# Layer 0 of a two-layer LoRA kernel on eight cores: its A and B rows fetched in one gather, and zero products placed among TensorE's waits

## The chip, the cores and the metric

One Trainium2 chip, eight cores. Every core runs the same program on its own 128 tokens. The metric is the device time of the slowest core, in microseconds. The cores share nothing but HBM, so the slowest core alone sets the time.

## What is computed

Each core has x of 128 tokens by 512, one adapter of 32 for layer 0 and one of 16 for layer 1. `A[idx]` is read from the inputs at run time.

```python
# layer 0: 512 -> 512, rank 16, with bias
x = x + (x @ W.T + b + (x @ A0[slot0]) @ B0[slot0] * 2.0)
# layer 1: 512 -> 1376 -> 512, rank 16 on all three products
gate = x @ W_gate.T + (x @ A_gate[slot1].T) @ B_gate[slot1].T * 0.5
up   = x @ W_up.T   + (x @ A_up[slot1].T)   @ B_up[slot1].T   * 0.5
act  = silu(gate) * up
x = x + act @ W_down.T + (act @ A_down[slot1].T) @ B_down[slot1].T * 0.5
```

## The kernel before

Every float32 product of weights is made of three float32r products: an operand is split into a rounded part `hi` and a rest `lo`, and hi·hi, lo·hi and hi·lo are summed in PSUM. ScalarE (ACT) rounds each weight piece to `w_hi` (`hi_piece`), VectorE (DVE) subtracts to get `w_lo` (`lo_piece`). TensorE (PE) then multiplies. All orders are written out by hand, engine by engine, with semaphores between them.

The stages that matter here, in PE's order:

- **Warm-up.** `WARM_UP` products of a zero tile with itself (128x512), which give nothing but activity.
- **x into PSUM.** Four transposes of `xT` put x itself in the two banks in which layer 0 accumulates (`l0[0]` and `l0[1]`, banks `gate1` and `up1`).
- **Layer 0.** W0 comes in four parts of 256 KB, (h, j): output half h, two of four K blocks j. `l0_hi(h, j)` is hi·hi and lo·hi of a part, `l0_lo(h, j)` the third product. Between them stand the product with A (`low`, four float32 products, which the profile shows as eight), scaled by DVE into `t0`, and `l0_lora(h)`, the product of `t0` with B and bias, which closes a half. `x1_transpose(h)` turns the finished half for layer 1.
- **Layer 1.** Twelve gate/up pieces (`gu_hi`, `gu_lo`: pieces 0 to 3 of 352 KB, 4 to 11 of 512 KB), then five of W_down, with the adapter's products between.

The queues: SyncE (SP) issues the index, the four parts of W0 (the last once `gathers_started` is 1), then all eighteen stream pieces back to back. ACT's queue issues x and the bias. GpSimd (POOL) makes six indirect gathers one after another, each of which raises `gathers_started` when its descriptors are out: A of layer 0 (128 rows of 256 bytes), B of layer 0 (16 rows of 2 KB), `t1`, two of `bgu`, `ad`. The rows are indexed by a small table `row_of` that DVE computes.

On PE the gather of A is waited for after `l0_lo(0, 0)`, that of B ahead of `l0_lora(0)`:

```python
l0_hi(0, 0)
l0_hi(0, 1)
l0_lo(0, 0)
eng.wait_ge(a0_in, 16)
...            # product with A
l0_lo(0, 1)
l0_hi(1, 0)
eng.wait_ge(b0_in, 16)
eng.wait_ge(t0_ok, 1)
l0_lora(0)
```

Of the kernel before, what the change touches and what calls it, by code (L numbers as in the profile page):

```python
# [13 lines left out]
P = 128  # L14
# [29 lines left out]
I_SLOT0, I_SLOT1, I_P, I_RANK, I_Q, I_GATE, I_UP, I_COLS = range(8)  # L44
R_A0, R_B0, R_1, R_2, R_COLS = range(5)

# [9 lines left out]
TOP = slice(F_LAST, F_LAST + Q)  # L56
WARM_UP = 7


def build():  # L60
# [11 lines left out]
    wd_last_d = dram("wd_last", [F_LAST, H])  # L72
    a0_d = dram("a0", [SLOTS0 * P, KT * RANK])
    b0_d = dram("b0", [SLOTS0 * RANK, H])
    t1_d = dram("t1", [SLOTS1 * Q, T1_COLS])
# [4 lines left out]
    with ExitStack() as ctx:  # L80
        def sb(name, shape, dt=F32):
            return ctx.enter_context(nc.sbuf_tensor(name, list(shape), dt))
# [14 lines left out]
        w0 = sb("w0_sb", [P, 2, KT, HALF])  # L97
        a0 = sb("a0_sb", [P, KT * RANK])

# [39 lines left out]
        x1T = [actT, down[0]]  # L139
        a1T = low  # L140
        agu_T = a1T[:, 0:KT * Q].rearrange("p (k r) -> p k r", k=KT)
# [5 lines left out]
        w_in = [sem(f"w_in{p}") for p in range(PIECES)]  # L147
        a0_in, b0_in, t1_in, bgu_in, ad_in = (sem(n) for n in ("a0_in", "b0_in", "t1_in", "bgu_in", "ad_in"))
        x0_hi_ok, x0_lo_ok, w0_hi_ok, w0_lo_ok = (sem(n) for n in ("x0_hi_ok", "x0_lo_ok", "w0_hi_ok", "w0_lo_ok"))
# [82 lines left out]
        with nc.Block() as block:  # L232

            @block.sync
            def _(sp):
                sp.dma_start(index[:, :], index_d).then_inc(index_in, 16)
                for h in range(2):
                    for j in range(2):
                        if (h, j) == (1, 1):
                            sp.wait_ge(gathers_started, 1)  # L240
                        sp.dma_start(w0[:, h, 2 * j:2 * j + 2, :], w0_d[h, j]).then_inc(w0_in[h][j], 16)
                for p in range(PIECES):
                    sp.dma_start(landing_view(p), dram_view(p)).then_inc(w_in[p], 16)

                sp.wait_ge(result_ok, 1)
                sp.dma_start(out_d[:, sides[0]], result[:, sides[0]]).then_inc(left_done, 16)
                sp.wait_ge(left_done, 16)

            @block.scalar
            def _(eng):  # L250
# [89 lines left out]
            def _(eng):  # L340
# [36 lines left out]
                eng.wait_ge(index_in, 16)  # L377
                for column, slot, within, per_slot in ((R_A0, I_SLOT0, I_P, P), (R_B0, I_SLOT0, I_RANK, RANK),
                                                       (R_1, I_SLOT1, I_Q, Q), (R_2, I_SLOT1, I_RANK, RANK)):
                    eng.scalar_tensor_tensor(  # L380
# [11 lines left out]
                w0_lo_part(1, 0)  # L392
                w0_lo_part(1, 1)
                eng.wait_ge(l0_ok, 1)
                eng.tensor_copy(x1[:, sides[0]], l0[0][:, 0:HALF]).then_inc(x1_left_ok, 1)
                lo_piece(0)
                x1_lo_half(0)
# [52 lines left out]
            def _(eng):  # L450
# [14 lines left out]

                gather(a0[:, :], a0_d, slice(0, P), R_A0, a0_in)
                gather(b0[0:RANK, :], b0_d, slice(0, RANK), R_B0, b0_in)
                gather(t1[TOP, :], t1_d, slice(0, Q), R_1, t1_in)
# [5 lines left out]
            def _(eng):  # L474

                eng.wait_ge(zeros_ok, 1)
                for _ in range(WARM_UP):
                    eng.matmul(down[0][:, :], zeros[:, 0:P], zeros[:, :], start=True, stop=True)  # L478

# [33 lines left out]
                eng.wait_ge(a0_in, 16)
                for k in range(KT):
                    last = eng.matmul(low[0:RANK, 0:TOK], a0[:, k * RANK:(k + 1) * RANK], xT[:, k],  # L515
                                      start=k == 0, stop=k == KT - 1)
                last.then_inc(t0_psum, 1)
                l0_lo(0, 1)
                l0_hi(1, 0)
                eng.wait_ge(bias_in, 16)  # L520
                eng.wait_ge(b0_in, 16)
                eng.wait_ge(t0_ok, 1)
                l0_lora(0)
                l0_lo(1, 0)
                l0_hi(1, 1)
                x1_transpose(0)
                l0_lo(1, 1)
                l0_lora(1)

                def gu_hi(p):  # L530
# [211 lines left out]
```

## Time and profile before

| | us |
|---|---|
| median of 3 runs | 56.77 (56.61 to 58.59) |
| the profiled execution | 57.3 |
| its slowest core, first to last instruction | 55.7 |
| its fastest cores | 49.3 |

The profiled execution is 1.6 us longer than its slowest core's span, which is what lies outside the instructions. Times in the rows below are microseconds from the start of a core's span. PE is TensorE's matmuls, PEld its weight loads; a group's "idle before" is the engine's idle time in front of it and what ended it. A granted clock of 1.00 is 2.4 GHz and 0.50 is 1.2 GHz. A core's clock record begins with its first change: ahead of that the rows say 1.00 whatever the clock was, and the length of a product tells it (a zero product of 512 columns takes 0.43 us at the low level, one of layer 1 0.235 us at the high one).

### The profile page before, as it was taken

How to read it: one execution, taken by the hardware profiler on the slowest of the kernel's cores; microseconds unless marked ns; L12 is line 12 of the kernel's file. 1: busy time of each engine (PE TensorE's matmuls, PEld its weight loads, DVE VectorE, ACT ScalarE, POOL GpSimd, SP SyncE). 2: the span in 40 equal slices, each digit the busy share in tenths (PEclk: the TensorE clock that was granted, in tenths of full speed). 3: DMA queues.
4: the chain of work that ended last, by engine and by line, in shares of the span. 5: the costliest groups of instructions: out<-in, count | busy, mean ns of one | idle time of the engine just before them, and what ended most of it. 6: DMA issues, size and time to landing. Idle time of an engine off the chain costs nothing.

```text
span 55.7 us, 812 instructions; the slowest of 8 cores (49.3 to 55.7 us)
## 1 busy us (share of the span) xinstructions
PE 47.1 (85%) x223; PEld 38.2 (69%) x223; DVE 30.3 (54%) x48; ACT 26.8 (48%) x39; POOL 6.3 (11%) x13
## 2 busy tenths in 40 slices
PE   0699661399999999999999777999999999999900
PEld 0577350258498597999987336877889999998600
DVE  1223460009182007896049999994999998702240
ACT  0464480045005406999603996958999904000000
POOL 2304876840000000000000000000000000000000
PEclk9999999555555555555899999999999999999999
DMA  0196978999999999999999999941000000000013
GB/s 0 46 310 157 253 66 254 217 244 275 293 279 265 382 394 376 294 347 376 320 266 344 341 370 342 338 135 62 0 0 0 0 0 0 0 12 0 0 61 127
DMA packets 4566, 10.52 MB, mean 189 GB/s; under 512 B 641, under 2 KB 897, under 8 KB 4562
## 3 DMA queue, kind: packets, MB, share of 16 engines
q1 hardware_dynamic: 4064, 9.64, 55.8%
q0 software_dynamic: 208, 0.43, 3.4%
q10 hardware_dynamic: 290, 0.40, 2.0%
q8 instruction: 2, 0.03, 0.3%
q14 instruction: 2, 0.02, 0.1%
HBM read 10.20 MB, written 0.26 MB: 188 GB/s over the span
## 4 chain that ended last, share of the span: by engine, by line
PE 69%; DMA 15%; DVE 5%; issue 4%; ACT 2%; ACTq 0%; DVEq 0%; POOLq 0%
DMA a_sb<-a,row_of 10%; PE gate L546 6%; PE gate L550 5%; PE up L561 5%; DMA index_sb<-index 5%; PE gate L561 5%; PE up L550 4%; PE up L546 4%; PE down_right L589 4%; PE down_left L587 3%; PE low L515 3%; DVE w_lo L344 2%; PE up L492 2%; PE up L495 2%; PE gate L495 2%
## 5 line engine op out<-in xcount | busy, mean ns | idle before, releaser
L344 DVE TENSOR_TENSOR w_lo<-raw_gu,w_hi 128x1024 fp32r<-128x1024 f32 (+1 forms) x12 | 12.9, 1106 | 0.0
L258 ACT ACTIVATE w_hi<-raw_gu 128x1024 fp32r<-128x1024 f32 (+1 forms) x12 | 11.2, 963 | 0.5 <-DMA raw_gu<-gu 0.4
L344 DVE TENSOR_TENSOR w_lo<-raw_wd,w_hi 128x1056 fp32r<-128x1056 f32 x4 | 5.0, 1250 | 0.0
L258 ACT ACTIVATE w_hi<-w_sb 128x512 fp32r<-128x512 f32 x4 | 2.5, 632 | 5.1 <-DMA w_sb<-w 5.0
L478 PE MATMUL down_left<-zeros 128*128 128x512 f32 x7 | 3.3, 647 | 1.9 <-DVE zeros L341 1.9
L546 PE MATMUL up<-w_hi,x_hi 128*128 128x512 f32 (+1 forms) x12 | 4.4, 451 | 0.4 <-ACT w_hi L258 0.4
L546 PE MATMUL gate<-w_hi,x_hi 128*128 128x512 f32 (+1 forms) x12 | 4.5, 462 | 0.0
L561 PE MATMUL up<-w_lo,x_hi 128*128 128x512 f32 (+1 forms) x12 | 3.8, 396 | 0.7 <-DVE w_lo L344 0.7
L561 PE MATMUL gate<-w_lo,x_hi 128*128 128x512 f32 (+1 forms) x12 | 4.3, 446 | 0.0
L258 ACT ACTIVATE w_hi<-raw_wd 128x1056 fp32r<-128x1056 f32 x4 | 4.3, 1108 | 0.0
L550 PE MATMUL up<-w_hi,x_lo 128*128 128x512 f32 (+1 forms) x12 | 4.2, 437 | 0.0
L550 PE MATMUL gate<-w_hi,x_lo 128*128 128x512 f32 (+1 forms) x12 | 4.1, 428 | 0.0
L478 PEld LDWEIGHTS down_left<-zeros 128*128 128x128 f32 x7 | 2.1, 324 | 2.3 <-issue 1.8
L515 PE MATMUL low<-xT_sb,a_sb 128*16 128x128 f32 x8 | 1.9, 411 | 2.0 <-DMA a_sb<-a,row_of 2.0
L546 PEld LDWEIGHTS up<-w_hi,x_hi 128*128 128x128 f32 x12 | 2.6, 236 | 1.1 <-issue 0.8
L561 PEld LDWEIGHTS up<-w_lo,x_hi 128*128 128x128 f32 x12 | 2.3, 209 | 1.5 <-issue 1.3
L344 DVE TENSOR_TENSOR w_lo<-w_sb,w_hi 128x512 fp32r<-128x512 f32 x4 | 2.7, 682 | 1.2 <-ACT w_hi L258 1.2
L550 PEld LDWEIGHTS up<-w_hi,x_lo 128*128 128x128 f32 x12 | 2.8, 236 | 0.4
L550 PEld LDWEIGHTS gate<-w_hi,x_lo 128*128 128x128 f32 x12 | 2.7, 235 | 0.3
L546 PEld LDWEIGHTS gate<-w_hi,x_hi 128*128 128x128 f32 x12 | 2.4, 229 | 0.8 <-issue 0.7
L561 PEld LDWEIGHTS gate<-w_lo,x_hi 128*128 128x128 f32 x12 | 2.6, 236 | 0.3
L515 PEld LDWEIGHTS low<-xT_sb,a_sb 128*16 128x16 f32 x8 | 1.0, 135 | 2.6 <-issue 2.2
(111 smaller groups left out, 88.5 us busy)
## 6 DMA issues: line engine op xcount, KB each, us to landing
raw_gu<-gu SPq DMA_DIRECT2D x8, 512.0 KB, 13.6
raw_wd<-wd SPq DMA_DIRECT2D x5, 512.0 KB, 16.6
raw_gu<-gu SPq DMA_DIRECT2D x4, 352.0 KB, 8.5
w_sb<-w SPq DMA_DIRECT2D x4, 256.0 KB, 5.0
xT_sb<-xT ACTq DMA_DIRECT2D x1, 256.0 KB, 3.2
t_sb<-wd_last SPq DMA_DIRECT2D x1, 192.0 KB, 12.4
out<-result SPq DMA_DIRECT2D x1, 128.0 KB, 1.8
out<-result ACTq DMA_DIRECT2D x1, 128.0 KB, 1.8
```

Source lines behind the costliest of these rows:

```text
L258: return eng.activation(out, in_, ACT.Copy, scale=scale)
L344: return eng.tensor_tensor(out, whole, f32(hi), ALU.subtract)
L478: eng.matmul(down[0][:, :], zeros[:, 0:P], zeros[:, :], start=True, stop=True)
L492: eng.matmul(l0[h][:, 0:HALF], x0_hi[:, k], w0_part(w_lo, h)[:, k, :], start=False, stop=False)
L495: eng.matmul(l0[h][:, 0:HALF], t0[0:RANK + 1, :], b0[:, sides[h]], start=False, stop=True).then_inc(l0_ok, 1)
L515: last = eng.matmul(low[0:RANK, 0:TOK], a0[:, k * RANK:(k + 1) * RANK], xT[:, k], start=k == 0, stop=k == KT - 1)
L546: eng.matmul(out, x1_hi[:, 2 * j + i], slot[:, i, :], start=j == 0 and i == 0, stop=False)
L550: eng.matmul(out, x1_lo[:, 2 * j + i], slot[:, i, :], start=False, stop=False)
L561: last = eng.matmul((gate, up)[s][c % 2][:, 0:cols], x1_hi[:, 2 * j + i], slot[:, i, :], start=False, stop=p == 3 and i == 1)
L587: eng.matmul(down[0][:, 0:HALF], part[:, act_slot(t), :], slot[:, i, 0:HALF], start=p == N_GU and i == 0 and part is act_hi, stop=False)
L589: eng.matmul(down[1][:, 0:HALF + RANK], part[:, act_slot(t), :], slot[:, i, HALF:WD_COLS], start=p == N_GU and i == 0 and part is act_hi, ...
```

## The change

A and B of layer 0 come in one gather. In HBM a row of the joint table `ab0` has, for each of 128 partitions, 64 numbers of A and 64 of B in column form (B transposed, K blocks side by side), 512 bytes. On the chip PE turns B's part back with four transposes into bank `gate0`, and ACT copies it to `b0` (`b0_ok`). That copy stands in ACT's queue between the second and the third part of W0.

`keep_busy(n)` issues n zero products into `down[1]`. There are eight in the warm-up (seven before), four after x's transposes, one after `l0_hi(0, 0)`, one before `l0_hi(1, 1)`, one after `l0_lora(1)` and one after `gu_lo(0)`.

PE waits for the gather right after `l0_hi(0, 0)` and one zero product; what stood ahead of that wait, `l0_hi(0, 1)` and `l0_lo(0, 0)`, now stands behind it. SP holds stream piece 2 until two gathers have started and piece 4 until four have. DVE takes the left half of x1 ahead of `w0_lo_part(1, 1)`.

```diff
-R_A0, R_B0, R_1, R_2, R_COLS = range(5)
+R_0, R_1, R_2, R_COLS = range(4)
-WARM_UP = 7
+WARM_UP = 8
...
                 for p in range(PIECES):
+                    if p in (2, 4):
+                        sp.wait_ge(gathers_started, p)
                     sp.dma_start(landing_view(p), dram_view(p)).then_inc(w_in[p], 16)
...
                     for j in range(2):
+                        if (h, j) == (1, 0):
+                            eng.wait_ge(b0T_psum, 1)
+                            round_to(b0[0:RANK, :], b0T[0:RANK, :]).then_inc(b0_ok, 1)
                         eng.wait_ge(w0_in[h][j], 16)
...
                 w0_lo_part(1, 0)
-                w0_lo_part(1, 1)
                 eng.wait_ge(l0_ok, 1)
                 eng.tensor_copy(x1[:, sides[0]], l0[0][:, 0:HALF]).then_inc(x1_left_ok, 1)
+                w0_lo_part(1, 1)
...
-                gather(a0[:, :], a0_d, slice(0, P), R_A0, a0_in)
-                gather(b0[0:RANK, :], b0_d, slice(0, RANK), R_B0, b0_in)
+                gather(ab0[:, :], ab0_d, slice(0, P), R_0, ab0_in)
...
+                def keep_busy(n):
+                    for _ in range(n):
+                        eng.matmul(down[1][:, :], zeros[:, 0:P], zeros[:, :], start=True, stop=True)
...
+                keep_busy(4)
                 l0_hi(0, 0)
+                keep_busy(1)
+                eng.wait_ge(ab0_in, 16)
+                for k in range(KT):
+                    last = eng.transpose(b0T[0:RANK, k * P:(k + 1) * P], ab0[:, (KT + k) * RANK:(KT + k + 1) * RANK],
+                                         ident[:, :])
+                last.then_inc(b0T_psum, 1)
+                for k in range(KT):
+                    last = eng.matmul(low[0:RANK, 0:TOK], ab0[:, k * RANK:(k + 1) * RANK], xT[:, k],
+                                      start=k == 0, stop=k == KT - 1)
+                last.then_inc(t0_psum, 1)
```

PE's queue from x's transposes to the first product with B, before; A is `a_sb`, B is `b_sb`, parts of W0 are `w_hi` and `w_lo`:

```order
2 L508 MATMUL gate<-ident_sb,xT_sb 128x128 x2
3 L508 MATMUL up<-ident_sb,xT_sb 128x128 x2
4 L484 MATMUL gate<-w_hi,act_hi 128x256 x2
5 L487 MATMUL gate<-w_hi,act_lo 128x256 x2
6 L484 MATMUL gate<-w_hi,act_hi 128x256 x2
7 L487 MATMUL gate<-w_hi,act_lo 128x256 x2
8 L492 MATMUL gate<-w_lo,act_hi 128x256 x2
9 L515 MATMUL low<-xT_sb,a_sb 16x128 x4
10 L492 MATMUL gate<-w_lo,act_hi 128x256 x2
11 L484 MATMUL up<-w_hi,act_hi 128x256 x2
12 L487 MATMUL up<-w_hi,act_lo 128x256 x2
13 L495 MATMUL gate<-b_sb,t 128x256
```

The same place after (`ab_sb` is the joint tile, L524 turns B, L528 is the product with A):

```order
2 L517 MATMUL gate<-ident_sb,xT_sb 128x128 x2
3 L517 MATMUL up<-ident_sb,xT_sb 128x128 x2
4 L484 MATMUL down_right<-zeros 128x512 x4
5 L493 MATMUL gate<-w_hi,act_hi 128x256 x2
6 L496 MATMUL gate<-w_hi,act_lo 128x256 x2
7 L484 MATMUL down_right<-zeros 128x512
8 L524 MATMUL gate<-ident_sb,ab_sb 16x128 x4
9 L528 MATMUL low<-xT_sb,ab_sb 16x128 x4
10 L493 MATMUL gate<-w_hi,act_hi 128x256 x2
11 L496 MATMUL gate<-w_hi,act_lo 128x256 x2
12 L501 MATMUL gate<-w_lo,act_hi 128x256 x4
13 L504 MATMUL gate<-b_sb,t 128x256
```

The products of part (0, 1) and the first `l0_lo` moved from ahead of the gather's wait to behind it, four transposes joined them there, and five zero products stand in front.

ACT's queue at the same place, after, with the semaphores that each waits for; before, the row of `b_sb` was not there:

```order
5 L262 ACTIVATE w_hi<-w_sb 128x512 [waits w0_in0_0]
6 L262 ACTIVATE w_hi<-w_sb 128x512 [waits w0_in0_1]
7 L262 ACTIVATE b_sb<-gate 16x512 [waits b0T_psum]
8 L262 ACTIVATE w_hi<-w_sb 128x512 [waits w0_in1_0]
9 L262 ACTIVATE w_hi<-w_sb 128x512 [waits w0_in1_1]
10 L262 ACTIVATE w_hi<-raw_gu 128x704 [waits w_in0]
```

So the last two parts of W0 and every later piece on ACT now stand behind the gather as well.

## Rows read from the trace of the kernel before

**Rows 1.** The page: the span, and PE's granted clock in 40 slices of it.
```profile
span 55.7 us, 812 instructions; the slowest of 8 cores (49.3 to 55.7 us)
...
PEclk9999999555555555555899999999999999999999
```

**Rows 2.** The view of cores: span and mean granted clock of each.
```profile
core 2: 49.3 us, clock 1.000
core 3: 54.9 us, clock 0.868
...
core 5: 49.3 us, clock 0.965
...
core 7: 55.7 us, clock 0.847
```

**Rows 3.** Core 7 by stretches: busy time of each engine, granted clock, DMA share, GB/s.
```profile
7.00:9.00 2.00, 1.19 (x9) 0.81 (x7) 0.89 (x2) 1.17 (x2) 1.46 (x3) 1.00 0.75 115
9.00:11.00 2.00, 0.37 (x2) 0.28 (x3) 0.00 (x0) 0.00 (x0) 1.46 (x3) 0.71 0.98 238
```

**Rows 4.** The products with A on cores 7, 3 and 2 (timeline, with the wait ahead).
```profile
10.63 1.86 PE L515 MATMUL low<-xT_sb,a_sb 128*16 128x128 f32 x8 [2.02 <-DMA a_sb<-a,row_of]
```
```profile
9.72 1.86 PE L515 MATMUL low<-xT_sb,a_sb 128*16 128x128 f32 x8 [1.10 <-DMA a_sb<-a,row_of]
```
```profile
9.21 1.05 PE L515 MATMUL low<-xT_sb,a_sb 128*16 128x128 f32 x8
```

**Rows 5.** Core 4 (clock falls after the wait for B), then core 3 (regained, lost again), by stretches.
```profile
11.00:13.00 2.00, 0.63 (x4) 0.29 (x2) 0.97 (x2) 0.97 (x2) 0.85 (x1) 1.00 0.95 297
13.00:15.00 2.00, 2.00 (x11) 1.86 (x10) 1.22 (x2) 0.00 (x0) 0.00 (x0) 0.62 1.02 290
```
```profile
10.00:13.00 3.00, 3.00 (x14) 2.12 (x12) 0.00 (x0) 1.42 (x2) 1.33 (x2) 0.50 1.00 270
13.00:16.00 3.00, 1.98 (x12) 1.38 (x12) 2.24 (x5) 0.00 (x0) 0.00 (x0) 0.98 1.00 258
16.00:20.00 4.00, 4.00 (x17) 2.77 (x15) 0.97 (x3) 2.11 (x5) 0.00 (x0) 0.56 1.01 321
```

**Rows 6.** The first layer 1 product on cores 7 and 2 (timeline).
```profile
18.73 0.96 PE L546 MATMUL gate<-w_hi,x_hi 128*128 128x352 f32 x2
```
```profile
15.15 0.59 PE L546 MATMUL gate<-w_hi,x_hi 128*128 128x352 f32 x2
```

**Rows 7.** PE's last wait of layer 1's first part, core 7, then core 2.
```profile
33.73 0.70 PE L561 MATMUL up<-w_lo,x_hi 128*128 128x512 f32 x2 [0.69 <-DVE w_lo L344]
```
```profile
27.22 0.71 PE L561 MATMUL up<-w_lo,x_hi 128*128 128x512 f32 x2 [0.56 <-DVE w_lo L344]
```

**Rows 8.** Who waited on core 2, 15 to 50 us: what ACT waited for.
```profile
ACT w_hi L258 <- DMA raw_gu<-gu: 1.1, 2, 0.8
```

**Rows 9.** Chain of core 7: start, length, what; four kinds of layer 0's work.
```profile
13.22 0.43 PE up L484 x2
...
14.08 1.15 PE gate L495 x2
...
16.80 0.43 PE actT L502 x2
```

**Rows 10.** Timeline of core 7: warm-up, second part of W0, stream pieces issued.
```profile
1.88 3.32 PE L478 MATMUL down_left<-zeros 128*128 128x512 f32 x7 [1.88 <-DVE zeros L341]
6.54 8.30 SPq L243 DMA_DIRECT2D raw_gu<-gu  x12
8.62 0.87 POOL L460 DMA_INDIRECT bgu_sb<-bgu,row_of  x1 [0.27 <-issue]
11.94 0.63 ACT L258 ACTIVATE w_hi<-w_sb 128x512 fp32r<-128x512 f32 x1 [3.68 <-DMA w_sb<-w]
```

**Rows 11.** DMAs of core 7: median us from issue to landing.
```profile
a_sb<-a,row_of POOLq DMA_INDIRECT x1, 5.6
b_sb<-b,row_of POOLq DMA_INDIRECT x1, 6.8
```

More of the change, by code:

```diff
@@ L72, in build @@
     wd_last_d = dram("wd_last", [F_LAST, H])
[L73 to L74 removed]
+    ab0_d = dram("ab0", [SLOTS0 * P, 2 * KT * RANK])
     t1_d = dram("t1", [SLOTS1 * Q, T1_COLS])
@@ L97, in build @@
         w0 = sb("w0_sb", [P, 2, KT, HALF])
-        a0 = sb("a0_sb", [P, KT * RANK])
+        ab0 = sb("ab0_sb", [P, 2 * KT * RANK])
         b0 = sb("b0_sb", [RANK + 1, H])
@@ L139, in build @@
         x1T = [actT, down[0]]
-        a1T = low
+        b0T, a1T = gate[0], low
         agu_T = a1T[:, 0:KT * Q].rearrange("p (k r) -> p k r", k=KT)
@@ L147, in build @@
         w_in = [sem(f"w_in{p}") for p in range(PIECES)]
-        a0_in, b0_in, t1_in, bgu_in, ad_in = (sem(n) for n in ("a0_in", "b0_in", "t1_in", "bgu_in", "ad_in"))
+        ab0_in, t1_in, bgu_in, ad_in = (sem(n) for n in ("ab0_in", "t1_in", "bgu_in", "ad_in"))
+        b0T_psum, b0_ok = sem("b0T_psum"), sem("b0_ok")
         x0_hi_ok, x0_lo_ok, w0_hi_ok, w0_lo_ok = (sem(n) for n in ("x0_hi_ok", "x0_lo_ok", "w0_hi_ok", "w0_lo_ok"))
@@ L377, in _ @@
                 eng.wait_ge(index_in, 16)
-                for column, slot, within, per_slot in ((R_A0, I_SLOT0, I_P, P), (R_B0, I_SLOT0, I_RANK, RANK),
-                                                       (R_1, I_SLOT1, I_Q, Q), (R_2, I_SLOT1, I_RANK, RANK)):
+                for column, slot, within, per_slot in ((R_0, I_SLOT0, I_P, P), (R_1, I_SLOT1, I_Q, Q), (R_2, I_SLOT1, I_RANK, RANK)):
                     eng.scalar_tensor_tensor(
@@ L474, in _ @@
             def _(eng):
+                def keep_busy(n):
+                    for _ in range(n):
+                        eng.matmul(down[1][:, :], zeros[:, 0:P], zeros[:, :], start=True, stop=True)
                 eng.wait_ge(zeros_ok, 1)
-                for _ in range(WARM_UP):
-                    eng.matmul(down[0][:, :], zeros[:, 0:P], zeros[:, :], start=True, stop=True)
+                keep_busy(WARM_UP)
                 def l0_hi(h, j):
@@ L509, in _ @@
                                is_transpose=True, start=k % 2 == 0, stop=False)
+                keep_busy(4)
                 l0_hi(0, 0)
+                keep_busy(1)
[8 more added lines that the diff above has]
+                last.then_inc(t0_psum, 1)
                 l0_hi(0, 1)
                 l0_lo(0, 0)
[L513 to L517, printed above, removed]
                 l0_lo(0, 1)
-                l0_hi(1, 0)
                 eng.wait_ge(bias_in, 16)
-                eng.wait_ge(b0_in, 16)
+                eng.wait_ge(b0_ok, 1)
                 eng.wait_ge(t0_ok, 1)
                 l0_lora(0)
+                l0_hi(1, 0)
+                x1_transpose(0)
                 l0_lo(1, 0)
+                keep_busy(1)
                 l0_hi(1, 1)
-                x1_transpose(0)
                 l0_lo(1, 1)
                 l0_lora(1)
+                keep_busy(1)
                 def gu_hi(p):
@@ L604, in _ @@
                 gu_lo(0)
+                keep_busy(1)
                 eng.wait_ge(t1_in, 16)
@@ L721 @@
         "wd_last": wd[(FT - 1) * P:],
-        "a0": tiles(np.asarray(L0_cond_lora_As)).reshape(SLOTS0 * P, KT * RANK),
-        "b0": np.asarray(L0_cond_lora_Bs).reshape(SLOTS0 * RANK, H),
+        "ab0": np.concatenate([tiles(np.asarray(L0_cond_lora_As)).reshape(SLOTS0, P, KT * RANK),
+                               tiles(np.asarray(L0_cond_lora_Bs).swapaxes(1, 2)).reshape(SLOTS0, P, KT * RANK)],
+                              -1).reshape(SLOTS0 * P, 2 * KT * RANK),
         "t1": np.concatenate([rows_gate, rows_up], 1).reshape(SLOTS1 * Q, T1_COLS),
```

## The prediction, made before the changed kernel ran

> **What bounds the kernel now.** I began with the view of cores, since eight cores with the same program should end together. They do not: the slowest ends at 55.7 us, cores 2 and 5 at 49.3, the four not shown at 52.8 to 54.6 [rows 1, 2]. The reader should see that the mean clock goes with it: 1.000 and 0.965 on the two fast ones, 0.847 on core 7. (Core 5's 0.965 of 49.3 us is 49.3 x 0.035 x 2 = 3.4 us at 1.2 GHz.) The page's clock row then says where core 7 lost its time: from the eighth slice to about the nineteenth, 9.8 to 26.9 us or so with slices of 1.4 us [rows 1].
>
> Next, what PE did before the clock fell, by stretches. On core 7 it was busy for 1.19 of 2 us and then for 0.37 of 2 [rows 3]; the idle time is the wait for A's gather, 2.02 us, which ended at 10.63 [rows 4]. The products behind it took 1.86 us, against 1.05 us on core 2, which was at the high level. Core 4 passed A in time, then was busy for only 0.63 of 2 us while it waited for B, and its clock fell in the next stretch [rows 5]. Core 3 lost the clock at A, had it back around 13 after 3.00 of 3 busy us, and lost it again after 1.98 of 3 busy us, in which it too waited ahead of B's product [rows 5]. So two gathers make two holes in PE's work, most cores fall into one of them, and the clock then stays low for 10 us and more although PE is fully busy.
>
> What that costs: layer 1 begins at 18.73 on core 7 and at 15.15 on core 2 [rows 6]. The last wait of layer 1's first part ends at 33.73 against 27.22 [rows 7]. Behind it both need 22.0 us (55.74 - 33.73, 49.25 - 27.22). The stream is not the bound of the slow core. On core 2 ACT waited 1.1 us for pieces in the same part [rows 8], so a core that comes to layer 1 a little later than 15.15 loses the first 1.1 us of that to nothing.
>
> **The change, part by part.**
>
> *Zero products ahead.* Seven took 3.32 us, modelled end included; 0.43 each at the low clock [rows 10]. Eight end at 1.88 + 3.42 = 5.3, x's four transposes (a pair is 0.43 [rows 9]) at 6.15, four more zero products between 7.0 and 7.9, `l0_hi(0, 0)` (0.86 low, 0.44 high) and one more at 7.7 to 9.1. PE is then busy without a break from 1.88. Before it was idle for part of that time, and not every core had the high clock by the A product. I expect all eight cores to get it by 8.5. Price on the path: nothing, because the gather lands later. If it landed at once, five products of 0.215 to 0.43 would be exposed, 1.1 to 2.1 us.
>
> *The joint gather.* GpSimd starts it when it started A's. A took 5.6 us to land on core 7 and B 6.8 [rows 11], both 32 KB; the joint one is 64 KB. The bounds are A's time unchanged and A's plus the difference, 0 to 1.2 us; less than zero is not to be had, since nothing ahead of it in the queues changes. I take 0.1, near the lower end, as A's packets are as many as before and B's was longer because it started behind the stream. It thus lands at about 8.6 on an early core, 9.8 on one like core 3, 10.6 on core 7 [rows 4]. The Trainium skill, "DMA: Bandwidth & Descriptors", section "Anatomy of one DMA — SWDGE (gpsimd) path", gives such a DMA a fixed 2.0 us and a part by bytes; an estimate from its 436 GB/s is 0.08 us for 32 KB more. Here the rows show 5.6 us for A, so most of the time is neither, and by the page's figure the sum would be what it is by mine.
>
> *The wait for B goes.* B needs no landing of its own. It costs four transposes (0.86 low, 0.5 high, bounded by the pairs of rows 9) and ACT's copy, bounded by 0.63, its time for a part of W0 [rows 10]. The copy is ready 1.3 us after landing, its product stands 2.7 us behind it on PE, so it is covered by the A products and the parts of W0.
>
> *Two groups moved behind the A wait.* `l0_hi(0, 1)` and `l0_lo(0, 0)`, 0.86 + 0.43 low, used to fill the time of the gather. PE's work from landing to layer 1 at 1.2 GHz: transposes 0.86, A 1.86, four `l0_hi` groups less the first 3 x 0.86, four `l0_lo` 4 x 0.43, two LoRA products 2 x 1.15, x1 transposes 0.43, zero products 2 x 0.43: 10.6 us, against 8.1 on core 7 before (18.73 - 10.63). At 2.4 GHz it is about 5.7 us: A 1.05, the others half, a little for short products.
>
> *ACT and DVE.* ACT's last two parts of W0 now queue behind landing + 0.7 + 0.6: on core 7 its last part would be done at 13.3 instead of 12.6 (11.94 + 0.63 [rows 10]), and piece 0 at 14.1. PE asks for them at 15 and 16.3. Nothing. DVE takes the half of x1 0.7 us sooner, which is what lets `x1_transpose(0)` stand one place earlier.
>
> *SP's holds.* Piece 2 waits for the second gather, which takes B's place. The fourth place is 8.62, the places are 0.27 + 0.87 apart [rows 10], so the second is issued by 6.34 + 0.87 = 7.2; SP comes to piece 2 about a microsecond after piece 0's 6.54. Piece 4 waits for the fourth, 8.62 + 0.87 = 9.5, a microsecond later than before. Queued behind it are all later pieces, and ACT for them. By then 256 + 4 x 352 KB are in the queue, over 5 us at the 238 to 321 GB/s of these stretches [rows 3, 5], so the queue does not run dry. Nothing.
>
> *The sum.* Case by case, against core 2's frame (layer 1 at 15.15, end 49.25, 1.1 us of slack).
> A core that stays at the high level: gather at 8.6, PE idle for about 1 us, layer 1 at 14.5 to 15.5, end 49.3. Even landing at 10.6 gives 16.4, end 49.4.
> A core like core 3, idle from 7.9 to 9.8, loses the clock near 9.7 and works without a break from then on. It had the clock back at about 13 before, after 3.00 of 3 busy us [rows 5]. By 13.1 it has done 3.3 of its 10.6 us, the rest takes half: layer 1 at 16.9, end 49.25 + 1.75 - 1.1 = 49.9.
> A core like core 7 has its hole until 10.6, behind the fall. Core 5 too was at the low level for 3.4 us and came back; I give this core twice that, from 9.8 to 16.7. That makes 6.1 of the 10.6 us at the low level, the rest takes 2.3: layer 1 at 19.0, end 49.25 + 3.9 - 1.1 = 52.0.
> With the zero products behind `gu_lo(0)` and in layer 0, stretches such as core 3's 1.98 of 3 should not come back.
> The slowest of eight is one of the last two kinds in most executions. I take 50.7, between 49.9 and 52.0. With 1.6 us around the span: **52.3 us** against this execution's 57.3. The median of 56.77 is 0.5 below that execution, a scatter that I leave in the range.
>
> **The rivals.**
> *A: one core stays low anyway.* For: six of eight did, and cores stayed low through whole stretches of PE 2.00 of 2; one of eight is enough. Against: only one hole is left, ahead of it PE is denser, behind it are 6 to 10 us without a wait. Such a core does its 10.6 us at 1.2 GHz, lands in layer 1 two microseconds later than before, and perhaps regains the clock sooner, at 17 to 24. Its end is between 53 and 55.5, the time 54.6 to 57.1.
> *B: slower.* PE's hole of the A wait is now longer, because 1.3 us of products moved behind it. If the clock of a late core falls there and comes back as late as before, at 26.9, the core has 10.6 instead of 8.1 us of low-clock work ahead of layer 1. The lag of 2.5 us is worth half once the clock is back: 55.7 + 1.3 = 57.0, and 58.6 with the rest. It decides from a landing of about 10 us on any core and no return before some 24 us. Against: the dense work of core 3 brought the clock back.
> *C: the change doesn't hold the clock at all, but does no harm.* The gathers land no earlier, the same cores fall. Their layer 1 begins as before within a microsecond: 56 to 57.5.
> *D: SP's hold starves the stream.* If the queue ran dry for the microsecond by which piece 4 is held, all cores would be that much later: 49.3 + 1.0, plus 1.6, 52 to 53.5, inside the range. Against it stand the bytes in the queue.
>
> **How the numbers follow.** The forecast (50.8 to 54.0) has a chance of 0.58, A 0.22, B 0.07, C 0.08, D 0.05. The lowest time is 49.3 + 1.5 = 50.8. The range goes from 50.8 to 56.3: it leaves out B, most of C and the last quarter of A, together under 0.2. A measurement of this kernel tells no difference within 2%, which is 55.6 to 57.9. Faster: forecast and D whole, half of A and more, 0.76. Same: the rest of A, C, a little of B, 0.16. Slower 0.08.
>
> **What would show it.** Right: granted clock 0.95 or more on every core, at most one short low stretch from 9.7 on; zero products without a gap up to 7.9; the A products' wait of 1 to 2.7 us as PE's only long one before 20; no wait ahead of the first product with B; layer 1 between 14.5 and 19; ends of all cores within 3 us. Step by step wrong: a gather that lands later than 11 (the 0.1 us); a wait for `b0_ok` over 0.3 us (ACT's queue); DMA share below 0.9 at 9 to 14 us (the hold). The whole is wrong if a core still shows the low clock from about 10 to 24: then A or B holds, and which is told by the begin of its layer 1.

## The result, and the profile after

Changed kernel: 52.56, 53.13, 57.37 and 57.58 us, median **55.25 us**; before, beside it, 56.93 us (56.61 to 58.59). The ratio is **0.93, 95% interval [0.9149, 0.9452]**; it is formed without the disturbed executions of either kernel, so the two at 57 us are in the median but not in it. Run again beside two experiments, the changed kernel had a median of 53.70 us (51.88 to 57.09, seven executions) against 57.62, ratio 0.9131 [0.8976, 0.9285]. The eleven together have a median of 53.70 too, and three are above 57. The forecast was 52.3, and its own range 50.8 to 54.0: the median of the first four lies above that, inside rival A's 54.6 to 57.1, and the median of the eleven lies in it.

The profiled execution took 52.56 us, 1.56 of it outside the slowest span. First the view of cores, which answers [rows 2]:

```profile
core 1: 51.0 us, clock 1.000
core 2: 50.5 us, clock 1.000
core 3: 49.5 us, clock 1.000
...
core 5: 50.1 us, clock 0.998
...
core 7: 49.3 us, clock 0.997
```

and its page, for [rows 1]:

```profile
span 51.0 us, 839 instructions; the slowest of 8 cores (49.2 to 51.0 us)
...
PEclk9999999999999999999999999999999999999999
```

No slice is low and the eight ends lie within 1.8 us, where they were 6.4 apart. Core 7 by stretches, the first two against [rows 3] and the last two against core 3's in [rows 5]:

```profile
7.00:9.00 2.00, 2.00 (x11) 1.55 (x11) 1.05 (x2) 0.63 (x1) 1.46 (x3) 1.00 1.06 137
9.00:11.00 2.00, 2.00 (x17) 1.50 (x16) 0.52 (x2) 1.26 (x3) 1.36 (x2) 1.00 0.81 237
10.00:13.00 3.00, 2.99 (x20) 2.14 (x19) 1.71 (x4) 1.23 (x4) 0.63 (x1) 1.00 1.01 284
13.00:16.00 3.00, 3.00 (x21) 2.43 (x19) 1.42 (x3) 2.06 (x4) 0.00 (x0) 1.00 1.03 278
```

PE (the first pair) is busy throughout, where it was idle for 2.4 of 4 us, and the clock column stays at 1.00. The timeline of core 7 shows why: start, length, and in brackets the wait ahead.

```profile
1.88 3.75 PE L484 MATMUL down_right<-zeros 128*128 128x512 f32 x8 [1.88 <-DVE zeros L348]
...
6.13 2.05 PE L484 MATMUL down_right<-zeros 128*128 128x512 f32 x4
...
8.72 0.60 PE L524 MATMUL gate<-ident_sb,ab_sb 128*16 128x128 f32 x4
...
9.25 1.05 PE L528 MATMUL low<-xT_sb,ab_sb 128*16 128x128 f32 x8
9.42 0.59 ACT L262 ACTIVATE b_sb<-gate 16x512 f32<-16x512 f32 x1 [1.56 <-PE gate L524]
10.48 0.28 DVE L396 TENSOR_SCALAR t<-low 16x128 f32<-16x128 f32 x1 [1.83 <-PE low L528]
...
11.37 0.69 PE L504 MATMUL gate<-b_sb,t 17*128 17x256 f32 x2
...
15.21 0.49 PE L563 MATMUL gate<-w_hi,x_hi 128*128 128x352 f32 x2
```

Against [rows 4]: the product with A begins at 9.25, not 10.63, and takes 1.05 us, not 1.86. Against [rows 6]: layer 1 begins at 15.21, not 18.73. The joint gather of 64 KB landed in 3.5 us here, where 32 KB had taken 5.6 on this core [rows 11]:

```profile
ab_sb<-ab,row_of POOLq DMA_INDIRECT x1, 3.5
```

This core had luck with its gather: on the three others for which the view gives a time it was 4.2 to 4.6 us, and A's alone had taken 3.7 to 4.4 on cores 4 to 6. Core 1, the slowest, shows both things that can still go wrong:

```profile
10.00 0.60 PE L524 MATMUL gate<-ident_sb,ab_sb 128*16 128x128 f32 x4 [1.92 <-DMA ab_sb<-ab,row_of]
...
10.53 1.05 PE L528 MATMUL low<-xT_sb,ab_sb 128*16 128x128 f32 x8
...
13.17 0.28 DVE L396 TENSOR_SCALAR t<-low 16x128 f32<-16x128 f32 x1 [4.30 <-PE low L528]
...
13.59 0.67 PE L504 MATMUL gate<-b_sb,t 17*128 17x256 f32 x2 [0.87 <-DVE t L396]
```

PE's product with A ended at 10.53 + 1.05 = 11.58, yet DVE, idle for 4.30 us and waiting for just that, began its copy at 13.17. On core 7 the same handover took 10.48 - 10.30 = 0.18 us. The trace also holds the time of every semaphore update. DVE's copy waits for two: `ones_ok`, which GpSimd had raised at 1.85, and PE's `t0_psum`, which was raised at 13.00 on core 1, 1.43 us behind the modelled end of the product, and at 10.31 on core 7, 0.01 us behind it. So the signal came late, and not DVE. The extra 1.4 us opened an idle time of 0.87 us on PE ahead of the first product with B. That **second wait** is what most of the experiments turn on.

In the executions at 57 us one core of the first four ended at 55.8 or 56.0 us with a mean clock of 0.878, while the cores at a clock of 0.99 or more averaged 49.9 us. A clock of 0.878 over 56 us is 56 x 0.122 x 2 = 13.7 us at 1.2 GHz.

### The profile page after: what moved, and what is told of

Its sections match the earlier page's. It is cut to its first block, busy times and chain, and to the rows that moved or that the text cites. A ratio compares the mean times of both kernels' runs of the same rounds, so it can differ in the third digit from the quotient of the medians.

```text
span 51.0 us, 839 instructions; the slowest of 8 cores (49.2 to 51.0 us)
## 1 busy us (share of the span) xinstructions
PE 42.2 (83%) x236; PEld 34.1 (67%) x236; DVE 30.2 (59%) x47; ACT 27.2 (53%) x40; POOL 5.4 (11%) x12
## 4 chain that ended last, share of the span: by engine, by line
PE 63%; DMA 14%; DVE 10%; issue 7%; DVEq 0%; POOLq 0%
DMA ab_sb<-ab,row_of 7%; DMA index_sb<-index 7%; PE up L578 6%; DVE w_lo L351 5%; PE low L528 5%; PE gate L563 4%; PE gate L567 4%; PE down_right L606 4%; PE down_left L604 4%; PE up L563 3%; PE up L567 3%; PE gate L578 3%; PE actT L594 2%; PE down_left L613 2%; PE down_right L615 2%
## 5 line engine op out<-in xcount | busy, mean ns | idle before, releaser
L351 DVE TENSOR_TENSOR w_lo<-raw_gu,w_hi 128x1024 fp32r<-128x1024 f32 (+1 forms) x12 | 12.9, 1106 | 0.0
L484 PE MATMUL down_right<-zeros 128*128 128x512 f32 x16 | 6.4, 515 | 1.9 <-DVE zeros L348 1.9
L484 PEld LDWEIGHTS down_right<-zeros 128*128 128x128 f32 x16 | 3.9, 257 | 2.8 <-issue 2.2
L563 PE MATMUL up<-w_hi,x_hi 128*128 128x512 f32 (+1 forms) x12 | 3.7, 390 | 0.4 <-ACT w_hi L262 0.4
L563 PE MATMUL gate<-w_hi,x_hi 128*128 128x512 f32 (+1 forms) x12 | 3.7, 388 | 0.0
L578 PE MATMUL gate<-w_lo,x_hi 128*128 128x512 f32 (+1 forms) x12 | 3.6, 385 | 0.0
L567 PE MATMUL up<-w_hi,x_lo 128*128 128x512 f32 (+1 forms) x12 | 3.5, 375 | 0.0
L567 PE MATMUL gate<-w_hi,x_lo 128*128 128x512 f32 (+1 forms) x12 | 3.5, 371 | 0.0
L563 PEld LDWEIGHTS up<-w_hi,x_hi 128*128 128x128 f32 x12 | 2.0, 189 | 1.1 <-issue 0.8
L262 ACT ACTIVATE bgu_st<-bgu_sb 32x1376 fp32r<-32x1376 f32 x2 | 2.7, 1342 | 0.0
L262 ACT ACTIVATE act_hi<-actT 128x256 fp32r<-128x256 f32 (+1 forms) x3 | 1.4, 460 | 2.4 <-PE low L594 1.6
## 6 DMA issues: line engine op xcount, KB each, us to landing
raw_gu<-gu SPq DMA_DIRECT2D x8, 512.0 KB, 13.1
t_sb<-wd_last SPq DMA_DIRECT2D x1, 192.0 KB, 12.9
```

The lines of the kernel that those rows point to most:

```text
L262: return eng.activation(out, in_, ACT.Copy, scale=scale)
L351: return eng.tensor_tensor(out, whole, f32(hi), ALU.subtract)
L484: eng.matmul(down[1][:, :], zeros[:, 0:P], zeros[:, :], start=True, stop=True)
L563: eng.matmul(out, x1_hi[:, 2 * j + i], slot[:, i, :], start=j == 0 and i == 0, stop=False)
L567: eng.matmul(out, x1_lo[:, 2 * j + i], slot[:, i, :], start=False, stop=False)
L578: last = eng.matmul((gate, up)[s][c % 2][:, 0:cols], x1_hi[:, 2 * j + i], slot[:, i, :], start=False, stop=p == 3 and i == 1)
```

## The experiments

For each kernel I also counted, over all its executions, the cores with a mean clock under 0.95 (fallen for long: 0.93 is 7 us low, 0.88 over 13). The count misses a core that had never risen: its record begins with the rise, and its mean clock reads about 1.00. "First four" are cores 0 to 3, "last four" 4 to 7. The experiments were run in three sets, each on a chip of its own beside the kernel before: first no zero products, zero products alone, no holds and old place; then joint gather alone, joint gather second, six zeros and both waits filled; then second wait filled, stream held and the changed kernel again. With so few executions of each, medians of kernels whose ranges overlap are not told apart.

| kernel | median us (lowest to highest), n | fallen, first four | last four |
|---|---|---|---|
| before, three sets | 56.95, 57.18, 57.62; n 11 each | 85 of 132 | 49 of 132 |
| changed, both sets | 53.70 (51.88 to 57.58), 11 | 5 of 44 | 0 of 44 |
| no zero products | 54.55 (53.98 to 55.44), 6 | 5 of 24 | 9 of 24 |
| zero products alone | 58.76 (56.91 to 59.79), 8 | 25 of 32 | 10 of 32 |
| joint gather alone | 56.87 (53.01 to 58.31), 7 | 8 of 28 | 5 of 28 |
| no holds of the stream | 53.57 (52.03 to 56.70), 7 | 1 of 28 | 1 of 28 |
| two groups in their old place | 53.33 (52.18 to 56.42), 8 | 5 of 32 | 0 of 32 |
| joint gather second | 58.66 (57.26 to 60.88), 7 | 14 of 28 | 16 of 28 |
| six zeros at the gather | 52.37 (52.09 to 56.23), 6 | 1 of 24 | 0 of 24 |
| second wait filled | 52.32 (52.07 to 54.99), 7 | 0 of 28 | 0 of 28 |
| both waits filled, no holds | **52.19 (51.76 to 53.26), 6** | 0 of 24 | 0 of 24 |
| stream held for the copy of A's product | 54.81 (52.63 to 56.81), 4 | 1 of 16 | 0 of 16 |

### Zero products: taken out, and put in alone

```diff
-WARM_UP = 8
+WARM_UP = 7
-                keep_busy(4)      # and the four keep_busy(1) of layers 0 and 1
```

> The changed kernel with all zero products taken out again but for the seven of the warm-up; joint gather, order and holds stay. Theory one (the zero products ahead of the gather's wait hold TensorE's clock): several of eight cores show the low clock from about 10 to 24 us, the slowest ends at 54 to 57, time 56 to 58.5. Rival (it is enough that B's own wait is gone): at most one core falls, time as after, 52.5 to 53.5 in the undisturbed runs.

The median was 54.55 us. Timelines of two cores, the wait for the gather and the product behind it, first core 4, then core 5:

```profile
8.96 1.01 PE L522 MATMUL gate<-ident_sb,ab_sb 128*16 128x128 f32 x4 [2.04 <-DMA ab_sb<-ab,row_of]
9.90 1.89 PE L526 MATMUL low<-xT_sb,ab_sb 128*16 128x128 f32 x8
```
```profile
10.85 1.01 PE L522 MATMUL gate<-ident_sb,ab_sb 128*16 128x128 f32 x4 [3.38 <-DMA ab_sb<-ab,row_of]
11.79 1.89 PE L526 MATMUL low<-xT_sb,ab_sb 128*16 128x128 f32 x8
```

Both are at the low level (1.89 us, not 1.05), and both cores ended at 52.4. They differ in how they came there: core 5 had the high level and lost it, core 4 had not had it yet, and neither had cores 2 and 6, whose records begin with a rise at 14.5 us (core 4's at 18.1). In the kernel before core 1 is such a core: 54.6 us at a mean clock of 1.000, a product with A of 1.87 us, the first rise at 24.8. In the changed kernel's profile all eight products with A took 1.05 us. So the zeros do two things: every core has the high clock ahead of the gather, and fewer lose it (14 of 48 cores fell here, 5 of 88 with them). The median lies between the two that I had expected, and no execution exceeded 55.44.

> The kernel before with the zero products alone (eight in the warm-up, four behind x's transposes, one behind the first l0_hi, and the three later ones); two gathers, no holds, old order. Theory one alone would give 51 to 53.5: every core reaches the high clock and keeps it. If B's wait (1.2 to 1.6 us on four cores before) is a hole of its own, some cores fall at 13 to 14 us as cores 4 and 6 did, ends at 53, time 54.5 to 56.

The zeros put into the kernel before made it **slower**, 58.76 against 56.95 us, above both of my expectations. Core 3 of it, by stretches and then its timeline:

```profile
9.00:11.00 2.00, 1.87 (x14) 1.47 (x14) 0.00 (x0) 0.63 (x1) 1.46 (x3) 1.00 0.80 265
11.00:14.00 3.00, 0.06 (x1) 0.00 (x0) 0.16 (x1) 0.79 (x1) 0.55 (x1) 0.93 0.96 290
14.00:17.00 3.00, 2.73 (x8) 2.02 (x9) 2.54 (x5) 0.00 (x0) 0.00 (x0) 0.50 1.08 276
```
```profile
9.13 1.03 PE L520 MATMUL low<-xT_sb,a_sb 128*16 128x128 f32 x8
...
13.84 0.28 DVE L390 TENSOR_SCALAR t<-low 16x128 f32<-16x128 f32 x1 [5.69 <-remote]
...
14.27 1.19 PE L498 MATMUL gate<-b_sb,t 17*128 17x256 f32 x2 [3.20 <-DVE t L390]
```

Early work at the high clock makes the product with A earlier (end 10.16), but the copy still came at 13.84. PE idled for 3.20 us, the clock fell, and the core ended at 56.7. The zeros make PE faster up to a wait whose end they don't move. Why that costs time and does not only fail to save it shows against core 3 of the kernel before. By the clock records both were low for 13.7 us. Before, the first 3.4 of them, 9.7 to 13.1, lay ahead of that same wait, which then ended at 13.76, and the rest at 16.5 to 26.8; here all of them, 13.6 to 27.2, lay behind it, and the core ended 1.8 us later.

### The joint gather alone, and the joint gather second

Alone: the order, warm-up and SP queue of before, with the one gather, B's transposes and ACT's copy.

> The kernel before with the joint gather alone: B turned by PE and copied by ACT, but the old order of layer 0, seven zero products in the warm-up and no others, no holds. If the joint gather carries most of the gain: 54 to 55.5, between the kernel without zero products (54.55) and before (56.95). If it is worth nothing without the zero products: 56.5 to 58.

Its median was 56.87 against 57.18 us, no difference, although cores fell less than half as often as in the kernel before beside it (13 of 56 against 44 of 88) and the best executions came to 53.0. One fallen core of eight is enough. Its profile has one that fell at the second wait alone, core 3:

```profile
8.79 0.60 PE L522 MATMUL gate<-ident_sb,ab_sb 128*16 128x128 f32 x4
9.32 1.05 PE L526 MATMUL low<-xT_sb,ab_sb 128*16 128x128 f32 x8
...
12.50 0.28 DVE L394 TENSOR_SCALAR t<-low 16x128 f32<-16x128 f32 x1 [3.84 <-remote]
...
12.93 0.67 PE L502 MATMUL gate<-b_sb,t 17*128 17x256 f32 x2 [1.48 <-DVE t L394]
```
```profile
11.00:14.00 3.00, 1.52 (x10) 1.01 (x10) 1.50 (x4) 1.42 (x2) 0.00 (x0) 1.00 0.98 254
14.00:17.00 3.00, 3.00 (x12) 2.12 (x11) 1.54 (x3) 1.18 (x3) 0.00 (x0) 0.51 1.01 255
```

PE did not wait for the gather here (no wait stands in the first line), and the product with A ran at the high level and ended at 10.37. The copy came 2.13 us later, PE idled for 1.48 us, the clock fell at 14.0 and came back at 24.3, and the core ended at 53.4, 2.5 us behind the next one.

```diff
+                gather(t1[TOP, :], t1_d, slice(0, Q), R_1, t1_in)
                 gather(ab0[:, :], ab0_d, slice(0, P), R_0, ab0_in)
-                gather(t1[TOP, :], t1_d, slice(0, Q), R_1, t1_in)
```

> The changed kernel with the joint gather issued second on GpSimd, behind the one for layer 1, so that it lands about 1.1 us later (10.3 to 11 us) and PE's idle stretch grows from 0 to 2.5 to about 1.5 to 3.6 us on every core. Theory (the length of that idle stretch decides whether the clock falls): half or more of the core executions lose the clock at 8.5 to 11, median time 55.5 to 58. Whether the work behind it brings the clock back shows in the share: 0.96 to 0.93 if it does, 0.88 or less if not. Rival (the late signal behind A, not the gather, makes the falls): no more falls than before the move, times only 1.1 us longer, 53.7 to 54.7.

It took 58.66 us. Core 0 by stretches, then its timeline:

```profile
10.00:13.00 3.00, 0.00 (x0) 0.00 (x0) 0.00 (x0) 0.00 (x0) 1.43 (x2) 1.00 1.03 297
13.00:16.00 3.00, 2.60 (x12) 1.39 (x12) 0.00 (x0) 1.59 (x4) 0.00 (x0) 0.59 1.02 286
16.00:19.00 3.00, 2.99 (x16) 2.28 (x16) 1.49 (x4) 0.72 (x2) 0.00 (x0) 0.84 0.97 302
19.00:22.00 3.00, 3.00 (x18) 2.45 (x19) 1.55 (x3) 1.45 (x3) 0.00 (x0) 1.00 1.00 339
```
```profile
6.85 1.37 POOL L466 DMA_INDIRECT ab_sb<-ab,row_of  x1 [0.30 <-issue]
...
13.40 0.92 PE L524 MATMUL gate<-ident_sb,ab_sb 128*16 128x128 f32 x4 [5.15 <-DMA ab_sb<-ab,row_of]
...
16.31 0.28 DVE L396 TENSOR_SCALAR t<-low 16x128 f32<-16x128 f32 x1 [7.02 <-PE low L528]
```

On this core the gather was issued 2.6 us later than in the changed kernel (6.85, not 4.26) and PE's work on it began 4.0 us later (13.40, not 9.40), 6.5 us from the issue; over the eight cores it was 1.5 us later and 3.4. PE idled for 5.15 us and the clock fell on all eight cores. In this profile each got it back, core 0 at 16.94, during dense work; the handover to DVE took 0.18 us on every core; the products had ended at 13.9 us or later. So the change needs the gather as the first in its queue. It does not rest on that alone: the joint gather by itself brought nothing, the zeros by themselves a loss, and both with the new order 3.3 us and more. What the order is worth without the zeros no run took apart: no zero products (54.55) and joint gather alone (56.87) differ in it, in the holds and in DVE's order, and their executions overlap (53.98 to 55.44, 53.01 to 58.31). And a long hole need not mean a long low stretch: why some cores come back after some 3 us and others after 13 stays open.

### The holds of the stream

```diff
-                    if p in (2, 4):
-                        sp.wait_ge(gathers_started, p)
```

> The changed kernel without SP's two waits for started gathers. If the holds do nothing, as predicted: same within 1%, 52.3 to 53.3 when no core loses its clock. If they delay the stream: cores such as core 2 (50.5 us after, 49.3 before) come back to 49.3, time 51.2 to 52. If they speed the gather up: it lands 0.5 us or more later here and more cores lose the clock, 55 to 57.5.

53.57 us against 53.70 over the changed kernel's eleven executions; cores at a high clock averaged 49.9 us with and without. The holds are worth nothing that shows. The slowest execution here, 56.70, has its fallen core among the last four (core 5, 55.1 us at 0.903), where no late signal was seen: the late signal is not the only cause of a long fall.

### What stands at the gather's wait

```diff
                 l0_hi(0, 0)
                 keep_busy(1)
+                l0_hi(0, 1)       # moved from behind the product with A
+                l0_lo(0, 0)
                 eng.wait_ge(ab0_in, 16)
```

> The changed kernel with l0_hi(0, 1) and l0_lo(0, 0) ahead of the gather's wait again, where they fill 0.65 us of it; W0's second part was ready 0.3 to 3 us ahead of the gather on all eight cores after. Theory one: the longest idle stretch of PE shrinks from 2.5 to about 1.8 us, fewer executions in which one core stays low, layer 1 begins 0.6 us sooner, slowest core 50.3, time 51.9. Rival (the order by landing matters): W0's second part is late on some core and delays the adapter's product and ACT behind it, time 52.5 to 53.5.

53.33 us, and all five fallen cores were among the first four. Filling the first wait with real work leaves that other cause untouched, and takes the same work out of the second wait: PE idled there for 0.64, 1.40, 1.64 and 1.17 us on cores 0 to 3 of the profile. On cores 2 and 3, which had not waited for the gather, the clock fell behind it, at 12.9 and 13.8, for 3.4 us; on core 1, with 1.40, it held.

The changed kernel with `keep_busy(6)` in place of `keep_busy(1)` ahead of the gather's wait:

> The changed kernel with six zero products in place of one directly ahead of the gather's wait, 1.1 us more of PE at the high clock. Theory: the gather's idle stretch shrinks to below 1.4 us, no core of either die falls there; what falls are left come from the late signal on cores 0 to 3. Undisturbed cores end up to 0.6 us later where the gather was early. Time 52.8 to 53.6, executions at 56 to 57.5 half as frequent or gone. Rival (more zero products only add work): 53.5 to 54, falls as before.

52.37 us, but one execution at 56.23 with core 3 at a clock of 0.906. In the profile core 2's gather came so late that PE idled for 2.07 us, and here the clock held; the core ended at 52.0:

```profile
11.75 0.60 PE L524 MATMUL gate<-ident_sb,ab_sb 128*16 128x128 f32 x4 [2.07 <-DMA ab_sb<-ab,row_of]
```

### The second wait filled

```diff
                 l0_lo(0, 1)
+                l0_hi(1, 0)
+                l0_lo(1, 0)
+                keep_busy(1)
                 eng.wait_ge(bias_in, 16)
                 ...
                 l0_lora(0)
-                l0_hi(1, 0)
-                x1_transpose(0)
-                l0_lo(1, 0)
                 keep_busy(1)
                 l0_hi(1, 1)
+                x1_transpose(0)
```

with ACT's copy of B behind its third part of W0, and `w0_lo_part(1, 0)` ahead of DVE's copy of `t`.

> The changed kernel with only the wait ahead of the first product with B filled: the products of W0's third part (both forms) and one zero product stand between the product with A and that wait, and ACT rounds the third part ahead of B, DVE takes its difference ahead of its copy of the product with A. The holds of the stream and the single zero product at the gather's wait stay. If the cores of 0 to 3 fall because the signal of the product with A reaches DVE late, as the idle time in front of the first product with B says, no execution has a core under 0.95 there and the median is 52 to 53 us. If it is the wait for the gather (idle times of 1.9 to 2.5 us on cores 1, 5, 6) that makes them fall, one execution in two or three still has a stuck core of about 56 us of span, as the changed kernel has, and the median is 53 to 56 us.

52.32 us, and 0 of 28 cores of the first four fallen. The slowest execution, 54.99, has two of the first four low for 3.4 us each (cores 1 and 2, clock 0.967 and 0.968, 52.5 and 53.4 us). The late handovers were still there. Core 1, profiled:

```profile
9.34 1.05 PE L528 MATMUL low<-xT_sb,ab_sb 128*16 128x128 f32 x8
...
12.10 0.28 DVE L397 TENSOR_SCALAR t<-low 16x128 f32<-16x128 f32 x1 [2.04 <-remote]
...
12.52 0.67 PE L504 MATMUL gate<-b_sb,t 17*128 17x256 f32 x2
```

DVE began 1.71 us behind the product's end, and PE no longer waited (on core 3, with 2.15 us, it waited for 0.48). The gather's wait can still make a core fall: core 6 of this execution waited for 2.63 us, was at the low level from 11.82 to 15.24 and ended at 52.4.

```profile
10.41 0.60 PE L524 MATMUL gate<-ident_sb,ab_sb 128*16 128x128 f32 x4 [2.63 <-DMA ab_sb<-ab,row_of]
```

> The changed kernel itself once more, beside the other two. Its first four executions were at 52.56, 53.13, 57.37 and 57.58 us, so the median says little. If half of its executions have a stuck core, the median lies anywhere between 53 and 57.5 us and some are over 56; if the two at 57 were chance, nearly all lie between 52.3 and 54 us, level with the kernel without the holds.

Four of the changed kernel's eleven executions have a core of the first four under 0.95 (54.74, 57.09, 57.37, 57.58 us). Three of the eleven are at 57. So the two at 57 were not chance, nor as frequent as half.

### Both waits filled

The holds out, the edit above, and `l0_hi(0, 1)`, `l0_lo(0, 0)` and one more zero product ahead of the gather's wait; `l0_hi(1, 0)`, `l0_lo(1, 0)` and a zero ahead of the first product with B.

> A version built from what the first runs showed: no holds; W0's second part ahead of the gather's wait, the third part (hi and lo) between the product with A and the first product with B, a zero product in each place; ACT rounds the third part ahead of B's copy. Both waits of layer 0 are filled with work that has to be done anyway. Theory (two waits make the falls, the gather's and the late signal of the product with A on cores 0 to 3): fewer than 1 in 20 core executions below 0.95, layer 1 begins 0.5 to 1 us sooner, times 51.3 to 52.5 with few above 54. Rival (the falls come from something else, such as the density behind the waits): as the kernel without holds, median 53.6, one execution in three at 56.

52.19 us, no execution above 53.26: the lowest median and the narrowest range, though with six executions it is not told apart from 52.32 and 52.37. In the profiled execution the eight spans are 49.5 to 50.2 us. Core 3 of it shows that ACT is served as late as DVE. It copies `b_sb` when B's four transposes are done, which was at 9.73, and PE still waited for that copy, for 1.09 us, at the high clock:

```profile
9.13 0.60 PE L525 MATMUL gate<-ident_sb,ab_sb 128*16 128x128 f32 x4
...
12.32 0.59 ACT L260 ACTIVATE b_sb<-gate 16x512 f32<-16x512 f32 x1 [3.80 <-remote]
12.50 0.28 DVE L395 TENSOR_SCALAR t<-low 16x128 f32<-16x128 f32 x1 [3.14 <-remote]
...
13.16 0.67 PE L502 MATMUL gate<-b_sb,t 17*128 17x256 f32 x2 [1.09 <-ACT b_sb L260]
```

Taken together: among the changed kernel and the four variants that leave the second wait as it is (no holds, old place, six zeros, stream held), 13 of 144 cores of the first four fell, in 10 of 36 executions; in the two that fill it, 0 of 52, in none of 13. What goes are the long falls: short ones (0.95 to 0.97, some 3.4 us low) were 13 of the 144 and are 4 of the 52. With core 3 of the joint gather alone and core 3 of the zero products alone, which fell at this wait in a profile, this shows that the second wait can make the first four fall. That it made the changed kernel's own stuck cores fall is likely, but none of these was profiled, and the filled one's 0 of 28 against 5 of 44 is thin by itself.

### Is it the stream that delays the signal?

```diff
-                    if p in (2, 4):
-                        sp.wait_ge(gathers_started, p)
+                    if p == 2:
+                        sp.wait_ge(t0_ok, 1)
```

> The changed kernel with SP's holds replaced by one: pieces 2 and later of the stream are issued when DVE has copied the product with A (about 11.3 us, where they are now issued from about 8 us on). It asks what makes the signal of the product with A reach DVE up to 1.6 us late on cores 0 to 3. If it is the transfers of the stream that the four cores have under way together, the delay is 0.2 us on all eight cores here. If it has another cause, cores 0 to 3 show delays of 0.6 to 2 us again. The kernel itself loses by it: 2 to 3 us of transfers move back behind 11.3 us and the span of an undisturbed core goes from 49.9 to 51 to 53 us.

The delays on cores 0 to 3 were 0.26, 0.33, 1.14 and 0.21 us. Smaller than elsewhere on three cores, but their products ended later too (11.4 to 12.2), and core 2 still shows 1.14. Inconclusive, with the traffic at most part of the cause. The high-clock cores averaged 50.0 us, not 51 to 53, so most have more slack in the stream than I gave them, but not all. Core 3 of the profile came to layer 1 at 17.1 us, a little ahead of core 1 of the changed kernel, and ended at 52.8 at a clock of 1.000, where that one ended at 51.0; ACT had waited 3.1 us for stream pieces on it. Part of the 54.81 us is that.

## Why the prediction was right or wrong

**Right: the main mechanism.** Holes in PE's work made the clock fall, and one gather with denser work ahead of it makes fewer cores fall (5 of 88, where it was 134 of 264). In the profiled execution none did. That the second hole was B's gather holds for some of the cores only: ahead of the first product with B, PE of the kernel before waited for B's gather on cores 4 and 6 (1.37 and 1.22 us), but for DVE on cores 0 and 3. The joint gather was costed at A's time plus 0.1: PE's transposes of B began at 8.7 us (core 7) to 10.0 (core 1), where I had 8.6, 9.8 and 10.6 for three kinds of core.

**Missed: "no wait ahead of the first product with B".** I had the copy of B hidden by the products with A and the parts of W0, and it is; I did not look at the other input. The sign was in the trace of before: on core 3 DVE's copy came 2.18 us behind the product with A (the product being 9.72 + 1.86 [rows 4]), and it was DVE that PE waited for there, in rows that I had not shown:

```profile
13.76 0.28 DVE L390 TENSOR_SCALAR t<-low 16x128 f32<-16x128 f32 x1 [5.43 <-remote]
...
14.18 0.67 PE L495 MATMUL gate<-b_sb,t 17*128 17x256 f32 x2 [1.02 <-DVE t L390]
```

What the runs show in place of "no wait": 0.87 us on core 1 of the changed kernel, up to 1.00 when it was run again. I put core 3's idle time there [rows 5] down to B's gather.

**Rival A was real.** One stuck core at 53 to 55.5 us of span with a chance of 0.22: of the eleven executions three had it (55.5 to 56.0), one more a pair at 52.8 and 53.2. Its price was right to half a microsecond, its place most likely wrong: I had it at a late gather on any core, but the changed kernel's stuck ones are all among the first four, and there were none where the second wait was filled. The one stuck core of the last four, without the holds, says that something else can do it too, perhaps the gather's wait; it was not profiled. Together with the next point that is enough for the median's distance, 53.7 against 52.3.

**Mis-sized: the slack of 1.1 us.** I let a core that comes to layer 1 late lose the first 1.1 us of it to nothing [rows 8]. The four cores that came to it first, at 15.21 to 15.96 (7, 4, 0 and 3), ended at 49.2 to 49.5; core 2, at 15.75, ended at 50.5, which I can't explain and leave aside. Core 1 came at 17.41 and ended at 51.0: 2.26 us later than the 15.15 of the frame and 1.75 longer than its 49.25. The slack was 0.5 us. It was the same on three cores with a low stretch of 3.4 us behind them (cores 2 and 3 of the old place and core 6 of the second wait filled, at layer 1 at 17.60, 18.06 and 18.83, ends 51.2, 51.7 and 52.4), which also came later than my 16.9. So cores low for some 3.4 us (clock 0.95 to 0.97) ended at 51.9 on average (five of them in the changed kernel's runs), where the case of core 3 had 49.9; and the high-clock cores averaged 49.9, not 49.3 to 49.4. The core-7 kind, 52.0, was rather 53.0 (two cores).

**Mis-sized: 5.7 us of work at the high clock.** From the first transpose to layer 1 it was 15.21 - 8.72 = 6.5 us on core 7: a pair of `l0` products takes 0.24 us where I had 0.22, a LoRA pair 0.69 instead of half of 1.15, and a small wait ahead of x1's transposes, which need DVE's copy, adds 0.2.

**Zero products: "nothing" on the path** held in this kernel, where they bring about 0.9 us of median (54.55 against 53.70, in ranges that overlap). In the kernel before they cost 1.8 us: with the second wait's end fixed, they only lengthen it, and the low stretch comes behind it.

**Holds: "nothing"** held. Rival D (the stream starved) did not appear: DMA share 0.81 at 9 to 11 us on core 7, below the 0.9 that I had named as the sign against it, at no cost. That test was badly chosen. Rivals B and C did not occur.

## What to carry to other kernels

When a clock falls after a hole, list every input of the instruction that waits, not only the one the wait is credited to, and take the handover's length (end of the producer to start of the consumer) as a number of its own. Put real work of the next stage into each wait on another engine, and judge a filler by the wait behind it: filler ahead of a wait whose end is fixed makes the hole longer. And with eight cores, count fallen cores over all executions, and look at the length of a known product for those that never rose; the median of four said 55.25 where eleven say 53.70.

## What the runs showed of the hardware

**PE's signals can reach other engines late on cores 0 to 3.** From the modelled end of the product with A to the start of DVE's copy, us, profiled executions:

| | core 0 | 1 | 2 | 3 | 4 to 7 |
|---|---|---|---|---|---|
| before | 2.10 | 0.18 | 0.20 | 2.18 | 0.18 |
| zero products alone | 2.08 | 3.89 | 0.36 | 3.68 | 0.18 |
| changed | 0.65 | 1.59 | 0.18 | 0.85 | 0.18 |
| changed, again | 1.57 | 0.86 | 0.18 | 1.71 | 0.18 |
| second wait filled | 1.81 | 1.71 | 0.18 | 2.15 | 0.18 |
| joint gather second (product ends at 13.9 or later) | 0.18 | 0.18 | 0.18 | 0.18 | 0.18 |

The copies that were late by more than 0.5 us began between 10.9 and 13.9 us, whenever the product had ended; nothing of the kind was seen on cores 4 to 7. It is the semaphore update itself that is late: behind the modelled end of the product it is recorded 1.43 us later on core 1 of the changed kernel, 3.52 on core 3 of the zero products alone, 0.01 on core 7. In the same stretch there are few updates of any semaphore: from 11 to 13 us core 1 of the changed kernel has 5, DMA landings included, and cores 4 to 7 have 32 to 44 each; from 13 to 15 us it has 40 and they have 27 to 44. Some of these records can be missing from a trace, so this is a hint and no proof. The cause is open: no kernel took the other three cores' work away, and the one that moved the stream did not decide it.

**The clock column can mislead early on.** Core 4 without zeros, by stretches:

```profile
10.00:13.00 3.00, 3.00 (x14) 2.21 (x14) 0.88 (x2) 2.40 (x4) 0.39 (x1) 1.00 1.03 286
```

It reads 1.00 here, but the product with A inside it took 1.89 us. The first change on record for that core is the rise at 18.1; ahead of it the length of a known product is the safer reading.

**Bytes are not what an indirect gather costs here.** From issue to landing, over the cores for which the view gives a time: issued first, 32 KB took 3.7 to 5.6 us (cores 4 to 7, before) and 64 KB 3.5 to 4.6 (cores 2, 4, 5 and 7, changed); issued second, 32 KB took 5.5 to 6.8 (B, before) and 64 KB 6.3 to 7.0 (cores 4 to 7, joint gather second). The place in the queue makes 2 us and more, the double size nothing that stands out. The Trainium skill, "DMA: Bandwidth & Descriptors", section "Anatomy of one DMA — SWDGE (gpsimd) path", has a fixed 2.0 us for such a DMA; all of these are above it, the shortest by 1.5 us.
